# Two PSUM banks for the scores and two for the rest of each layer, and the router in groups of batches

### Which function is being tuned?

```python
x = x + attn(layernorm(x), quantized wq, wk, wv, wp, biases)      # 16 heads of 16
x = x + xattn(layernorm(x), ctx, ctx, Wq, Wk, Wv, Wo)             # rope on q and k, 16 heads
# experts, on xf = layernorm(x)
logits = xf @ Wr + br
topv, topi = top_k(logits, 2); gates = softmax(topv)
rank = cumsum(sel, axis=0) - sel            # how many tokens before this one chose the expert
keep = (sel > 0) & (rank < 1024)
h = gelu(einsum('ecd,edh->ech', xg, W1) + b1); out = einsum('ech,ehd->ecd', h, W2) + b2
x = x + scatter_add(out * gate)
```

### Which lines change?

In each layer two banks now hold scores, of one half of the heads at a time, and the other two hold everything else; q, k and v of a layer have two buffers, so that the next batch's projections can be made while this one's scores are worked on. The stage lists are new, with lags up to 8 turns where they went up to 4, and all turns are written out, with no rolled loop. The softmax shift is rounded to bf16 once instead of kept as a high and a low part, and is turned once for each half. The context comes in already turned, by a transpose on the host, and is split by ACT and POOL. The router's small steps run once for a group of 6, 6, 6, 6, 4, 2, 1 and 1 batches; its gates move from DVE to POOL.

```diff
+AHEAD = 2
 LOGITS_LAG, RANK_LAG = 1, 2
+GROUPS = (6, 6, 6, 6, 4, 2, 1, 1)
+RING = 18
+GROUP_END = [sum(GROUPS[:g + 1]) - 1 for g in range(len(GROUPS))]
+GROUP_OF = [g for g, m in enumerate(GROUPS) for _ in range(m)]
+
...
 PE_ORDER = order_of("""
-    a1.columns_b r4.rank c2.project_v a0.turn_x c3.turn_o a1.weigh c3.project_out c2.turn_q a1.turn_back
-    c2.turn_k a0.project_qk r3.turn c2.rows_b a1.turn_o r3.logits a0.project_v c2.rows_a a1.project_out
-    a0.turn_q c2.turn_max c2.columns_a a0.turn_k c2.columns_b a0.rows_b a0.rows_a c1.turn_x c2.weigh
-    c1.project_qk a0.turn_max c2.turn_back a0.columns_a
+    a2.rows_b c4.columns_a c3.project_qk a1.project_v a1.turn_q a2.turn_max_b c4.rows_b a2.columns_b a1.turn_k
+    c3.project_v a2.weigh c4.turn_max_b c3.turn_q a2.turn_back a1.rows_a c3.turn_k a2.turn_o c4.columns_b
+    a2.project_out c4.weigh c3.rows_a a0.turn_x a1.turn_max_a c4.turn_back a1.columns_a c4.turn_o
+    a0.project_qk r5.turn c4.project_out r5.logits c3.turn_max_a c2.turn_x r6.rank
 """)
 ACT_ORDER = order_of("""
-    a0.split_x c2.split_v a1.take_o c2.turned_q r3.turned a0.split_qk a1.turned_o a0.split_v a0.turned_q
-    c2.exp_a c2.exp_b c1.split_x r3.gate c2.take_o a0.exp_a a0.exp_b c1.split_qk c2.turned_o
+    c4.take_o a0.split_x c4.turned_o r5.turned a1.exp_a c2.split_x a0.split_qk c3.exp_a a0.split_v a0.turned_q
+    a1.exp_b c2.split_qk c2.split_v a1.take_o r5.gate c2.turned_q a1.turned_o c3.exp_b c1.split_ctx
 """)
 DVE_ORDER = order_of("""
-    a0.norm_stats c4.residual a0.norm_aggr r4.norm_stats r4.norm_aggr a2.invert a0.norm_apply c3.turned_k
-    r4.norm_apply a2.normalize c3.max_b r4.logits a1.split_qk c3.max_a c3.max_high c3.max_low r4.top
-    c3.turned_max a2.residual c2.norm_stats c2.norm_aggr a1.turned_k c2.norm_apply r4.which r4.which_float
-    a1.max_b c2.split_x r4.one_hot a1.max_a a1.max_high r4.gate_sum a1.max_low r4.chosen r4.gate_first
-    a1.turned_max c2.rotate r4.gate_second c3.invert r4.ranks c3.normalize r4.rank_of r4.limit r4.place
-    c2.split_qk a0.split_x
+    c3.rotate a2.turned_max_b r5.norm_stats a0.norm_stats c4.max_b a0.norm_aggr a1.turned_k c3.split_qk
+    a0.norm_apply c4.turned_max_b a2.invert a2.normalize a1.max_a c3.turned_k r5.norm_aggr a2.residual
+    r7.rank_of c2.norm_stats r5.norm_apply a1.turned_max_a r6.which_float c4.invert c4.normalize a0.split_x
+    c2.norm_aggr r7.limit c3.max_a r6.one_hot r6.chosen r7.place c2.norm_apply c4.residual r6.total r5.logits
+    c3.turned_max_a r5.top r5.which r6.ranks c2.split_x a1.max_b a0.split_qk
 """)
 POOL_ORDER = order_of("""
-    a0.norm r4.norm c2.norm c2.rotate r4.count r4.scatter
+    c3.norm c3.split_ctx r8.scatter c3.rotate r7.gates r6.gap a0.norm r5.norm
 """)
...
+GROUPED = ("gap", "gate", "gates", "which_float", "one_hot", "chosen", "total", "rank", "ranks", "rank_of", "limit", "place")
+
+
+def instances(stage, b):
+
+    if stage in GROUPED:
+        return [g for g, end in enumerate(GROUP_END) if end == b]
+    if stage == "scatter":
+        return [i for i in range(BATCH) if GROUP_END[GROUP_OF[i]] + (i - GROUP_END[GROUP_OF[i]] - 1 + GROUPS[GROUP_OF[i]]) == b]
+    return [b] if 0 <= b < BATCH else []
...
-        bank = {s: [banks4[s][:, (i - 1) % 4, :] for i in range(4)] for s in "ac"}
-        pair = {s: [banks4[s][:, 2 * half:2 * half + 2, :].rearrange("p o k -> p (o k)") for half in range(2)] for s in "ac"}
...
+        score_pair = {s: banks4[s][:, 0:2, :].rearrange("p o k -> p (o k)") for s in "ac"}
+        score = {s: [banks4[s][:, i, :] for i in range(2)] for s in "ac"}
+        work = {s: [banks4[s][:, 2 + i, :] for i in range(2)] for s in "ac"}
...
             def project_qk():
                 after(e, v["xT_lo"], b)
+                reuse(e, v["oT"], b - AHEAD + 1)
+                if s == "c":
+                    after(e, v["ctx_lo"], b)
+                    reuse(e, rv["logits"], b - AHEAD - LOGITS_LAG + 1)
+                    reuse(e, rv["rank_read"], ranked(b - AHEAD))
...
             def turn_q():
                 after(e, v["qk_lo"], b)
-                reuse(e, v["oT"], b)
-                turn_head("tq", 3, "qT_ps")
+                if s == "c":
+                    after(e, v["rope_read"], b)
+                turn_head("tq", 1, "qT_ps")
 
             def turn_k():
                 after(e, v["qk_lo"], b)
-                reuse(e, v["x_out"], b)
+                after(e, v["v"], b)
                 turn_head("tk", 0, "kT_ps")
 
...
             def rows(half):
                 if half == 0:
-                    after(e, v["v"], b)
-                    if s == "c":
-                        after(e, v["rope_read"], b)
-                        if not (isinstance(b, int) and b < LOGITS_LAG):
-                            e.wait_ge(rv["logits"], b - (LOGITS_LAG - 1))
-                        if not (isinstance(b, int) and b < RANK_LAG):
-                            e.wait_ge(rv["rank_read"], b - (RANK_LAG - 1))
-                after(e, v["qT"], b)
-                after(e, v["kT"], b)
+                    after(e, v["qT"], b)
+                    after(e, v["kT"], b)
+                    reuse(e, v["p_b"], b)
+                else:
+                    after(e, v["p_a"], b)
                 scores(half, "qT", "kT", False).then_inc(v["s_a" if half == 0 else "s_b"], 1)
 
-            def turn_max():
-                after(e, v["nm"], b)
-                e.transpose(bk[1][:, 0:P // 2].bitcast(BF16), t["nm"][:].rearrange("p a b c -> p (a b c)"),
-                            identb[:]).then_inc(v["nmT_ps"], 1)
+            def turn_max(half):
+                tag = "ab"[half]
+                after(e, v[f"nm_{tag}"], b)
+                e.transpose(score[s][0][:, 0:P // 2].bitcast(BF16), t["nm"][:, half].rearrange("p o c -> p (o c)"),
...
             def columns(half):
-                after(e, v["nmT"], b)
+                after(e, v["nmT_a" if half == 0 else "nmT_b"], b)
                 scores(half, "kT", "qT", True).then_inc(v["st_a" if half == 0 else "st_b"], 1)
 
             def weigh():
                 after(e, v["p_a"], b)
                 after(e, v["p_b"], b)
+                after(e, v["qT"], min(b + AHEAD - 1, BATCH - 1))
...
             def turn_back():
                 after(e, v["os"], b)
+                after(e, v["kT"], min(b + AHEAD - 1, BATCH - 1))
...
+                    m = e.transpose(wk[0][:, g * P:(g + 1) * P], t["os"][:, g * P:(g + 1) * P], ident[:])
                 m.then_inc(v["rows_ps"], 1)
 
...
+                    m = e.matmul(dst, ones_r[:], bias2[:, 3, :], start=False, stop=True)
                 m.then_inc(v["y_ps"], 1)
 
...
+            def rank(g):
+                after(e, rv["sel"], g)
+                after(e, ev["c"]["oT"], min(GROUP_END[g] + RANK_LAG, BATCH - 1))
+                after(e, rv["logits"], min(GROUP_END[g] + RANK_LAG - LOGITS_LAG, BATCH - 1))
+                reuse(e, rv["rank_read"], g)
+                first, m = GROUP_END[g] + 1 - GROUPS[g], GROUPS[g]
+                ranks = room[:, DIM + EXPERTS:DIM + EXPERTS + m * EXPERTS].rearrange("p (b e) -> p b e", e=EXPERTS)
+                e.matmul(ranks, before[:], R["sel"][:, first:first + m, :], start=True, stop=False, skip_group_check=True)
+                for i in range(m - 1):
+                    e.matmul(ranks[:, i + 1:, :], onesb[:], R["sel"][:, first + i:first + i + 1, :].broadcast_to([P, m - 1 - i, EXPERTS]),
+                             start=False, stop=False, skip_group_check=True)
+                for i in range(g + 1):
+                    mm = e.matmul(ranks, onesb[:], R["total"][:, i:i + 1, :].broadcast_to([P, m, EXPERTS]), start=False,
+                                  stop=i == g, skip_group_check=True)
...
+            def split_ctx():
+                e.wait_ge(s_ctx, 16 * b + 16)
+                reuse(e, v["v_ps"], b)
+                e.activation(t["xT_hi"][:, 1].rearrange("p j q -> p (j q)"), ctx_now[:], ACT.Copy).then_inc(v["ctx_hi"], 1)
...
             def turned_q():
                 after(e, v["qT_ps"], b)
-                e.activation(t["qT"][:].rearrange("p g q -> p (g q)"), bk[3][:].bitcast(F16),
+                reuse(e, v["st_b"], b - 1)
+                e.activation(t["qT"][:, b % 2].rearrange("p g q -> p (g q)"), wk[1].bitcast(F16),
                              ACT.Copy).then_inc(v["qT"], 1)
...
             def row_max(half):
-
                 after(e, v["s_a" if half == 0 else "s_b"], b)
-                ch.mark(e.tensor_reduce(t["nmax"][:, half * HALF:(half + 1) * HALF],
-                                        pair[s][half].rearrange("p (i k) -> p i k", k=P), AX.X, ALU.max, negate=True))
...
-            def max_high():
-
-                ch.wait()
-                ch.mark(e.tensor_copy(t["nm"][:, :, 0, :], both))
-
-            def max_low():
-                ch.wait()
-                e.tensor_tensor(t["nm"][:, :, 1, :], both, t["nm"][:, :, 0, :], ALU.subtract).then_inc(v["nm"], 1)
...
```

(149 more changed lines are left out.)

229 lines of the change are left out of this document (103 added, 126 removed).

### What does the profiler show before the change?

One profiled execution on the slowest core, in us unless ns is written; L12 is line 12 of the kernel. 1 busy time (PEld: TensorE's weight loads), 2 busy tenths in 40 slices (PEclk: granted clock), 3 DMA queues, 4 the chain that ended last, 5 costly groups with the idle time before them and its releaser, 6 DMA issues. The chain is left out here.

```text
span 1188.2 us, 29537 instructions
## 1 busy us (share of the span) xinstructions
PE 1033.8 (87%) x10817; PEld 844.8 (71%) x10817; DVE 826.4 (70%) x2478; ACT 546.5 (46%) x891; POOL 407.9 (34%) x537
## 2 busy tenths in 40 slices
PE   2689899898998999989989886289999999999997
PEld 1467676766767667666766664169888898888986
DVE  8377888888888888888888875264656545566453
ACT  2245555555555555555554552133444334434332
POOL 5012232232322323223232231123634546355462
PEclk9599999999999999999999996589999999999999
DMA  9400000000000000000000000313506144160522
GB/s 330 192 10 16 28 23 22 27 27 23 26 22 27 22 18 25 18 22 18 13 24 19 24 24 10 127 56 96 137 7 142 16 126 121 21 142 11 131 28 26
DMA packets 48880, 65.24 MB, mean 55 GB/s; under 512 B 4466, under 2 KB 43703, under 8 KB 47696
## 3 DMA queue, kind: packets, MB, share of 16 engines
q1 hardware_dynamic: 36560, 50.13, 12.5%
q0 software_dynamic: 12288, 14.69, 7.2%
HBM read 37.41 MB, written 29.62 MB: 56 GB/s over the span
## 5 line engine op out<-in xcount | busy, mean ns | idle before, releaser
L1003 PE MATMUL o_bank<-w_hi,g_hi 128*128 128x256 f32 x512 | 151.9, 297 | 11.6 <-DVE g_lo L1111 11.6
L1031 ACT ACTIVATE act_out<-h_bank,b_now 128x512 f32<-128x512 f32 x128 | 87.1, 688 | 151.8 <-PE h_bank L986 135.1
L1003 PE MATMUL o_bank<-w_lo,g_hi 128*128 128x256 f32 x512 | 147.7, 288 | 0.0
L1003 PE MATMUL o_bank<-w_hi,g_lo 128*128 128x256 f32 x512 | 147.6, 288 | 0.0
L1109 DVE CAST g_hi<-act_out 128x512 fp32r<-128x512 f32 x128 | 87.0, 680 | 49.4 <-ACT act_out L1031 49.2
L1072 POOL TENSOR_TENSOR w_lo<-w_raw,w_hi 128x2048 fp32r<-128x2048 f32 x15 | 69.1, 4607 | 147.6 <-ACT w_hi L1044 79.5
L701 POOL TENSOR_TENSOR rot<-rope 128x512 f32<-128x512 f32 x32 | 41.0, 1280 | 211.2 <-DVE rope L551 211.2
L1003 PEld LDWEIGHTS o_bank<-w_hi,g_hi 128*128 128x128 f32 x512 | 100.2, 196 | 16.8 <-DVE g_lo L1111 16.7
L1134 DVE TENSOR_TENSOR y<-o_bank,b_t 128x256 f32<-128x256 f32 x64 | 27.2, 425 | 121.2 <-PE o_bank L1003 120.9
L1083 POOL DMA_INDIRECT out<-yw,token x64 | 104.4, 1631 | 16.4 <-issue 16.2
L489 ACT ACTIVATE a_p<-a_banks 128x1024 f32<-128x1024 f32 x64 | 62.1, 1024 | 96.2 <-PE a_banks L354 96.2
(11 more groups left out here) (224 smaller groups left out, 2726.4 us busy)
## 6 DMA issues: line engine op xcount, KB each, us to landing
w_raw<-in_L_ffn_W SPq DMA_DIRECT2D x16, 1024.0 KB, 6.5
expert_rows<-empty SPq DMA_DIRECT2D x8, 1040.0 KB, 17.3
rows<-expert_rows SPq DMA_DIRECT2D x16, 520.0 KB, 4.0
ctx_now<-in_ctx SPq DMA_DIRECT2D x32, 128.0 KB, 2.0
out<-x_all SPq DMA_DIRECT2D x32, 128.0 KB, 1.9
x_all<-in_x SPq DMA_DIRECT2D x1, 3968.0 KB, 15.8
expert_rows<-r_xn,r_sidx POOLq DMA_INDIRECT x64, 2.5
b_t<-in_L_ffn_b SPq DMA_DIRECT2D x1, 1024.0 KB, 9.5
```

The costliest lines, as they stand in the source:

```text
L1003: mm = pe.matmul(o_bank[r % 2][:, 0:DIM], l[:, m, r * P:(r + 1) * P], w[:, m, :], start=k == 0, stop=k == 3 * MT - 1)
L1031: a.activation(act_out[m % 2][:], h_bank[m % 4][:], ACT.Gelu, bias=b1_now[:, m:m + 1]).then_inc(gelu_s, 1)
```

### What were the times without the change?

| what | us |
|---|---|
| median of 3 runs | 1187.38 (1185.44 to 1188.23) |
| the profiled execution, its own time | 1189.93 |
| its span in the profile | 1188.2 |
| PE busy in the span | 1033.8 (87%) |
| DVE busy | 826.4 (70%) |
| ACT busy | 546.5 (46%) |
| POOL busy | 407.9 (34%) |

### What happened to the run time?

Run time went down by 4.0%.

| what | before | after |
|---|---|---|
| median, us | 1187.81 (4 runs, 1185.44 to 1190.69) | 1141.27 (4 runs, 1137.06 to 1143.06) |
| ratio, 95% interval | | 0.9602 (0.9568 to 0.9636) |
| the profiled execution, its own time | 1189.93 | 1141.09 |
| its span in the profile | 1188.2 | 1139.3 |

A forecast was written before the change was run, and what follows sets the result against it. The prediction took PE's work plus its waits for hops through DVE to set the loop's turn. 1187.4 us less 38 for the turns plus 9 for the ends gave about 1158 us, with 1132 to 1184 holding it 8 times in 10.

The forecast's parts named there:

- half of PE's waits closed: Loop turn: with DVE loose and next projections beside the scores, most of PE's 1.9 us waiting closes, not all.
- DVE's relief: DVE's work in a turn of the loop falls from 17.1 us to about 13.8 us.
- The turn of 19.3 us: Loop over batches after the change: a turn takes 19.3 us, with 18.3 us of PE work.
- the turn before it: Loop before the change: about 9.75 turns in 200 us, so 20.5 us each, 18.6 PE work and 1.9 waiting.
- 38 us for the turns: Loop over batches: 1.2 us less a turn, times 32, saves 38 us.
- 18.3 us of PE work: PE's work in a turn after the change, counted down from 18.6 us.
- PE's own work hardly falls: PE in a turn: context transposes go, 0.38 us; each layer gets one more transpose of maxima; 18.3 us left.
- The ends: Start and end of the loop: the deeper pipeline adds almost one partly filled turn, 9 us given back.
- The experts: Expert part after the loop: unchanged.
- The strongest way to the other side: Layer c's two working banks' round outlasts a turn's PE work: turn 20.6 us, kernel about 1199; slower by over 0.2%: 0.11.

### Why was the prediction right in its range and wrong in several of its steps?

**The main cause.** The kernel got faster because PE and DVE have less to do in a turn; banks of their own for the scores were not needed for the gain in the total. With the four shared banks and the old lists kept, and everything else of the change made or stood in for, the kernel took 1141.45 us, against 1141.27 us for the change itself and 1187.8 us before. From the other side, putting 2.8 us of work a turn back on DVE in the changed kernel cost 20.8 us, and putting only the three bias matmuls of a turn back from 128 rows to 2 cost 20 us. The two were not put back together, so whether they add up to 41 of the 46.5 us is not shown. Writing the loop out brought nothing clear of the noise (ratio 1.0003, interval 0.9972 to 1.0034). Of the 1.9 us by which the turn got shorter, 1.4 came with the old banks and lists, from 21.3 to 19.9 us, nearly all of it as less PE work (19.3 to 18.1 us, waits 2.0 to 1.8). The new banks, the new lists and the grouping together bring the other 0.5 us: PE's work is 0.3 us more, its waits are 0.8 us less. And they are a trade: the 30 turns took 580 in place of 599 us, and the end of the loop is 22 us longer.

**Faster, with half of PE's waits closed: right, for two reasons together.** The prediction said that a loose DVE, and projections that can run beside the scores, would close most of PE's waits. It put DVE's relief at 3.3 us a turn; DVE's busy time fell from 17.8 to 15.3 us, 2.5: consecutive operations overlap (the durations of a turn of before add up to 20.9 us where DVE is busy 17.8, and those of after to 17.8 us where it is busy 15.3), so the durations fell by nearly what was forecast, and a row of 150 ns is less than 150 ns of queue. PE's waiting halved, from 2.0 to 1.05 us, and with DVE loaded again it was 1.76, so a loose DVE is needed for it. It is not enough: with the old banks and lists, and DVE down to 16.3 us a turn, PE still waited 1.8 us.

**The turn of 19.3 us: right, partly by luck; the turn before it: wrong.** The prediction took a turn before as 200 us by 9.75 instances, 20.5 us, and the saving as 1.2 us. A rounded count of 9 or 10 can't carry that: from one result of layer a to the next it was 21.3 us before and is 19.4 after, so 1.9 us are saved in each turn. That step, 38 us for the turns, is the term that was mis-sized; 58 us were measured over 30 turns. The 19.3 us stood on 18.3 us of PE work, and 18.4 were measured, but by two errors that cancel: the count started from 18.6 us, where PE's work was 19.3, and took 0.3 off, where it fell by 0.9. Nor do its own terms give 18.3: 18.6 less 0.38, with two more turnings of maxima that last 0.22 us each, is up to 18.7.

**"PE's own work hardly falls": wrong, and this is the missed mechanism.** The count had only the context's transposes and the turning of the maxima. The bias matmuls grew from 2 to 128 rows in the diff, and with the same columns they looked free. In the changed kernel, with the bias back at 2 rows, the bias matmul of 256 columns between 128-row ones held PE 0.32 us until the next start and the one ahead of it 0.21 us; with 128 rows both took 0.12 us. The 2 rows made the turn 20.2 us in place of 19.4, and PE's work in it 19.2 in place of 18.4. The Trainium skill, "TensorEngine Tiling (Array Packing)", section "Tiling Modes", says that changing the tiling mode drains the engine; if a 2-row matmul counts as another mode, one between 128-row ones pays on both sides by that rule. The trace agrees with both gaps, and in the kernel before a 128-row bias matmul took 0.21 us ahead of 64-row score matmuls and not 0.12; neither shows that a drain is the cause. The Trainium skill's "TensorE: Matmul & The Clock Gate", section "Why this matters for your kernels", has a single small-K matmul take the same time as one of K=128; here, among 128-row neighbours, it did not, and the measurement decides.

**The gains depend on each other.** The same widening in the kernel before brought 10.6 us, about half of the 20 us that it is worth in the changed one. There PE's work fell by 0.5 us a turn and its waits grew by 0.3; in the changed kernel 2 rows made the work 0.8 us more and left the waits as they were. DVE was busy for 17.8 of 21.3 us there and for 15.3 of 19.4 here, which fits, but the banks and the lists differ as well, and the runs don't part them.

**The ends: right in sign, too small.** The prediction gave 9 us back for the deeper pipeline. From layer a's last result to the last scatter the kernel took 44.4 us before and takes 63.7 after, 19.3 more; the start is 7.2 us shorter, so 12 us net. Of the 19.3, 6.8 are layer c's longer way, as forecast. The other 12.5 are mostly a new queue: the router's groups and POOL's list leave several batches' scatters to the last turns, and POOL needs about 2.65 us for each batch. Before, the last scatter began 2.2 us after the last index was ready; now it begins 13 us after. The last index is ready at 702.7 us, in DVE's timeline of the changed kernel, and POOL's timeline there shows what it still has to do:

```profile
702.56 0.16 DVE L707 TENSOR_TENSOR r_sidx<-r_gs,r_drop 128x2 int32<-128x2 f32 x1
```

```profile
704.37 1.06 POOL L761 DMA_INDIRECT expert_rows<-r_xn,r_sidx  x1 [0.56 <-issue]
705.73 0.98 POOL L761 DMA_INDIRECT expert_rows<-r_xn,r_sidx  x1 [0.30 <-issue]
...
707.09 0.99 POOL L761 DMA_INDIRECT expert_rows<-r_xn,r_sidx  x1 [0.16 <-POOL pool_spare L79]
708.39 0.97 POOL L761 DMA_INDIRECT expert_rows<-r_xn,r_sidx  x1 [0.30 <-issue]
...
709.75 0.99 POOL L761 DMA_INDIRECT expert_rows<-r_xn,r_sidx  x1 [0.16 <-issue]
711.05 0.97 POOL L761 DMA_INDIRECT expert_rows<-r_xn,r_sidx  x1 [0.30 <-issue]
...
714.32 1.05 POOL L761 DMA_INDIRECT expert_rows<-r_xn,r_sidx  x1 [0.56 <-issue]
715.67 0.97 POOL L761 DMA_INDIRECT expert_rows<-r_xn,r_sidx  x1 [0.30 <-issue]
```

Four batches' scatters stand after the last index, and PE does 0.41 us of work from 700 to 720 us. That is the hole in PE's row of slices, a stretch in which the clock is granted at 0.50 as well (1.2 GHz). The experts, which the prediction left unchanged, took 2.8 us less.

**The strongest way to the other side**, a round of layer c's two working banks longer than PE's turn, did not happen: PE was busy 94.6% of the steady stretch at full clock.

**What stays open.** The kernel with the old banks had the gates' steps left out in place of grouped, and lists that were not made for it; how much of the 0.5 us a turn and of the 22 us at the end belongs to the banks, to the lists and to the grouping was not separated. The missing gates hardly shorten its end: from layer c's last result to the last scatter it took 9.7 us, where the kernel before took 10.0. Nor was DVE's share of the gain with the old banks parted from PE's: only the bias matmuls were tried alone there. The context's turning on the host and the single rounding of the maxima were not tried alone.

### What carries over to other kernels?

Take the length of a turn from the distance of one stage's instances, never from a count in a window: a third of an instance too many was 0.8 us a turn here, some 25 us over the loop. In a pipeline with two engines near full, price a removal from one engine by what the other leaves: the same matmuls were worth 10.6 us where DVE was busy for 84% of the turn and 20 us where it was busy for 79%, in a kernel with other banks and lists as well. Grouping small steps saves their overhead in every turn, but look at the last group: what it releases together must still pass through one queue.

### What did the runs show of the hardware?

A matmul of 2 rows between 128-row ones is dearer than one padded with zeros to 128 rows: 0.32 in place of 0.12 us to the next start for 256 columns, with 0.21 in place of 0.12 us for the matmul ahead of it; three of them a turn made 0.8 us. Ahead of 64-row matmuls the padded one took 0.21 us and the 2-row one 0.31. And an in-order queue makes the place of a stage worth more than its length: a 0.72 us split on POOL, put ahead of the norm while its input came late, made the turn some 4 us longer (1265.49 against 1141.45 us when only its source on ACT was moved). Part of the 4 us is PE's own work, 19.7 in place of 18.1 us a turn, at a granted clock of 0.91 in place of 1.00.
